# A scan step whose error rows are turned by VectorE, with its rates made a step ahead

**Trace summary.** How to read it: one execution, slowest core, us unless ns; L and a number is a source line. 1 busy time by engine, 2 the same in 40 slices (tenths; PEclk the granted TensorE clock), 3 DMA queues, 4 the chain that set the end, 5 groups by cost and what they waited for, 6 DMA issues and landing times.

```text
span 1310.1 us, 25223 instructions
## 1 busy us (share of the span) xinstructions
PE 1187.4 (91%) x7419; PEld 793.8 (61%) x7419; DVE 815.3 (62%) x3916; ACT 331.3 (25%) x679; POOL 441.8 (34%) x755
## 2 busy tenths in 40 slices
PE   4869999999999999999999999998999999899993
PEld 2336666666666666666666666675666666655552
DVE  5496777677776777777677677754666555542224
ACT  1161212122121221212212122102444444431221
POOL 0004445544455444544445544420111111120112
PEclk9885656556665566566566556579999999979997
DMA  3027000000000000000000000005000000510112
GB/s 125 1 105 292 0 0 0 0 0 0 0 0 0 0 0 0 0 0 0 0 0 0 0 0 0 0 1 210 19 19 18 18 18 0 208 62 17 36 44 73
DMA packets 12392, 41.41 MB, mean 32 GB/s; under 512 B 3073, under 2 KB 6897, under 8 KB 10545
## 3 DMA queue, kind: packets, MB, share of 16 engines
q1 hardware_dynamic: 10256, 35.61, 7.5%
q0 software_dynamic: 2112, 5.51, 1.3%
HBM read 37.38 MB, written 5.56 MB: 33 GB/s over the span
## 4 chain that ended last, share of the span: by engine, by line
PE 70%; DVE 17%; ACT 6%; issue 5%; DMA 2%; POOL 0%; POOLq 0%; DVEq 0%; SPq 0%; ACTq 0%
PE bank L494 14%; PE bank L591 7%; PE bank L530 5%; PE bank L516 5%; PE bank L541 3%; ACT m_b L1292 3%; PE bank L575 3%; PE bank L549 3%; PE bank L484 3%; PE bank L489 3%; PE bank L599 3%; PE bank L762 2%; PE bank L537 2%; PE bank L729 2%; PE bank L787 2%
## 5 line engine op out<-in xcount | busy, mean ns | idle before, releaser
L494 PE MATMUL bank<-m_b,p_bd 128*128 128x128 f32 x904 | 297.4, 457 | 0.5 <-ACT m_b L1292 0.5
L494 PEld LDWEIGHTS bank<-m_b,p_bd 128*128 128x128 f32 x904 | 219.1, 316 | 47.7 <-issue 46.7
L1440 POOL TENSOR_TENSOR outer<-m_g,arena 128x512 f32<-128x512 f32 x112 | 141.1, 1260 | 274.3 <-DVE m_g L947 274.3
L1286 ACT ACTIVATE cols<-cols 128x1 f32<-128x1 f32 x112 | 22.7, 203 | 514.1 <-DVE cols L969 514.1
L541 PE MATMUL bank<-ident,m_g 128*128 128x128 f32 x448 | 144.1, 419 | 0.0
L1447 POOL TENSOR_TENSOR m_g<-m_g,outer 128x384 f32<-128x384 f32 x112 | 123.7, 1104 | 8.8
L1059 DVE TENSOR_REDUCE arena<-bank 112x1 f32<-112x375 f32 x128 | 70.0, 547 | 79.3 <-PE bank L591 78.5
L591 PE MATMUL bank<-tables,arena 128*112 128x375 f32 x256 | 104.6, 492 | 9.3 <-ACT arena L1318 7.1
L541 PEld LDWEIGHTS bank<-ident,m_g 128*128 128x128 f32 x448 | 101.1, 241 | 13.1 <-POOL m_g L1447 9.9
L1466 POOL TENSOR_TENSOR arena<-tables,small 128x448 f32<-128x448 f32 x32 | 29.8, 933 | 219.1 <-PE bank L591 177.2
L1292 ACT COPY m_b<-bank 128x512 f32<-128x512 f32 x112 | 65.6, 586 | 94.1 <-PE bank L541 94.1
(11 more groups left out here) (235 smaller groups left out, 2139.3 us busy)
## 6 DMA issues: line engine op xcount, KB each, us to landing
tables<-in_w_r SPq DMA_DIRECT2D x8, 1536.0 KB, 11.3
arena<-ks_dram SPq DMA_DIRECT2D x4, 1792.0 KB, 11.4
arena<-in_ctx_t SPq DMA_DIRECT2D x8, 375.0 KB, 3.1
rows_dram<-in_c_zero SPq DMA_DIRECT2D x1, 1792.0 KB, 16.5
arena<-rows_dram POOLq DMA_DIRECT2D x14, 128.0 KB, 2.3
out_dram<-w_out POOLq DMA_DIRECT2D x14, 128.0 KB, 2.0
arena<-in_w_shared SPq DMA_DIRECT2D x1, 1536.0 KB, 7.6
mask_i<-in_mask SPq DMA_DIRECT2D x8, 187.5 KB, 3.8
```

The costliest lines, as they stand in the source:

```text
L494: last = mm(st_bank[:, c * P:(c + 1) * P], flat_p, m_b[:, c, :], start=False, stop=False, skip_group_check=True)
L1440: nc.gpsimd.tensor_tensor(outer[:, :, :].rearrange("p c (n b) -> p c n b", b=B), spread(g_a, 2, N), spread(ks_all[:, bass.ds(t, 1), :].rea ...
```

**Timings so far.**

| | before |
|---|---|
| time, median of 3 runs | 1311.77 us (1311.57 to 1313.27) |
| span of the profiled execution | 1310.1 us |
| TensorE busy | 1187.4 us, 91% |
| VectorE busy | 815.3 us, 62% |
| ScalarE busy | 331.3 us, 25% |
| GpSimd busy | 441.8 us, 34% |
| mean granted TensorE clock | 0.733 of full |
| chain that ended last: TensorE, VectorE, ScalarE, issue | 70%, 17%, 6%, 5% |

**Reference program.**

```python
def _newton_schulz(G):
    a, b, c = (3.4445, -4.775, 2.0315)
    X = G.T / (jnp.linalg.norm(G) + 1e-07)
    for _ in range(NS_STEPS):          # NS_STEPS = 1
        A = X @ X.T
        Bm = b * A + c * (A @ A)
        X = a * X + Bm @ X
    return X.T

def step(carry, inp):
    S, m = carry
    xi, ki, qi, di = inp
    eps = di / (1.0 + di * jnp.sum(ki * ki, axis=-1, keepdims=True))
    err = jnp.einsum('bdn,bn->bd', S, ki) - xi
    grad = (eps * err)[..., None] * ki[:, None, :]
    m = BETA * m + grad
    S = S - ALPHA * jax.vmap(_newton_schulz)(m)
    y = jnp.einsum('bdn,bn->bd', S, qi)
    return ((S, m), y)
_, ys = jax.lax.scan(step, (S0, m0), inps)
y = ys.transpose(1, 0, 2) + D * xt
y = y * (zt * jax.nn.sigmoid(zt))
return y @ out_proj_w.T
```

**Patch.** TensorE computes the base terms and the error of a step with output rows grouped by a 32-column block and the four channel tiles side by side, so that VectorE can turn the rows with its 32 x 32 block transpose, straight from PSUM (`turn_e`). The matrix products `minus_x` and `to_inner` are gone. The reciprocal of a step, its eps (now on GpSimd) and x times eps (GpSimd) are made during the step before, in two buffers; g becomes the turned rows times eps, minus that product (two VectorE operations). The product with the gram matrix takes the vector for the error weights as eight more columns (`y_bd`), and w_bd comes from its result in one operation. The polynomial and p_bd move to the next step, behind g; S is updated there in two groups, behind the mg products. All four transposes of m go ahead of the gram product. Saving y moves from VectorE to ScalarE, and gating takes four rows at once. The core of the diff:

```diff
...
-            e_bank, a_bank, mg_bank, sp_bank = bank[0], bank[1], bank[2], bank[4]
+            e_bank, mg_bank, sp_bank = bank[0], bank[2], bank[4]
             g2_bank, st_bank, mt_bank = bank[5], bank[6], bank[7]
             flat_p = p_bd[:, :, :].rearrange("p n b -> p (n b)")
 
             def base_terms(kq_t):
 
-                for c in range(C):
-                    last = mm(e_bank[32 * c:32 * c + kq_t.shape[1], 0:P], kq_t, s_b[:, c, :], start=True, stop=False,
-                              skip_group_check=True)
+                for a in range(C):
+                    last = mm(e_bank[32 * a:32 * a + kq_t.shape[1], 0:P], kq_t, s_b[:, :, 32 * a:32 * a + 32],
+                              start=True, stop=False, skip_group_check=True)
                 last.then_inc(base_ready, 1)
-
-            def minus_x(t):
-                mm(a_bank[:, 0:C * B], neg_ident[:, :], x_a[:, bass.ds(t, 1)].rearrange("p o c b -> p (o c b)"),
-                   start=True, stop=False, skip_group_check=True)
-
-            def to_inner():
-
-                mm(a_bank[:, 0:2 * C * B], e_c[:, :], pick[:, :], start=False, stop=True,
-                   skip_group_check=True).then_inc(a_ready, 1)
 
             def s_update(cs):
                 for c in cs:
@@ -505,6 +500,7 @@
             mm(st_bank[:, :], flat_p, zeros, start=True, stop=False, skip_group_check=True)
             mm(e_bank[:, 0:P], flat_p, zeros[:, 0:P], start=True, stop=True, skip_group_check=True)
             mm(mg_bank[:, 0:P + B], flat_p, zeros[:, 0:P + B], start=True, stop=True, skip_group_check=True)
+            mm(g2_bank[:, 0:N + B], flat_p, zeros[:, 0:N + B], start=True, stop=True, skip_group_check=True)
             base_terms(kq[:, 0, :])
             with pe.Fori(0, L // 2) as i:
                 for par in range(2):
@@ -512,18 +508,10 @@
 
                     pe.wait_ge(mb_ready, LEAD + t)
                     pe.wait_ge(wbd_ready, LEAD + t)
-                    for c in range(C):
-                        last = mm(e_bank[32 * c:32 * c + B, 0:P], w_bd[:, :], m_b[:, c, :], start=False, stop=True,
-                                  skip_group_check=True)
+                    for a in range(C):
+                        last = mm(e_bank[32 * a:32 * a + B, 0:P], w_bd[:, :], m_b[:, :, 32 * a:32 * a + 32], start=False,
+                                  stop=True, skip_group_check=True)
                     last.then_inc(err_ready, 1)
-                    pe.wait_ge(y_saved, LEAD + t)
-                    minus_x(t)
-                    pe.wait_ge(e_copied, t + 1)
-                    to_inner()
-
-                    pe.wait_ge(pbd_ready, LEAD + t)
-                    pe.wait_ge(sb_ready, LEAD + t)
-                    s_update((0,))
 
                     pe.wait_ge(g_ready, t + 1)
                     for c in range(C):
@@ -531,11 +519,14 @@
                                   m_g[:, c, :, :].rearrange("p n b -> p (n b)"), start=True, stop=True,
                                   skip_group_check=True)
                     last.then_inc(mg_ready, 1)
-                    s_update((1, 2))
+
+                    pe.wait_ge(pbd_ready, LEAD + t + 1)
+                    pe.wait_ge(sb_ready, LEAD + t)
+                    s_update((0, 1))
 
                     pe.wait_ge(ur_ready, t + 1)
                     mm(sp_bank[:, 0:N + 1], spread_u[:, :], u_row[:, :], start=True, stop=True).then_inc(spread_ready, 1)
-                    s_update((3,)).then_inc(s_ready, 1)
+                    s_update((2, 3)).then_inc(s_ready, 1)
 
                     def turn_m(c):
                         return nc.tensor.transpose(mt_bank[:, c * P:(c + 1) * P], m_a[c], ident[:, :])
@@ -543,31 +534,26 @@
                     pe.wait_ge(ma0_ready, LEAD + t + 1)
                     turn_m(0)
                     pe.wait_ge(ma_ready, t + 1)
-                    for c in range(1, C - 1):
-                        turn_m(c)
+                    for c in range(1, C):
+                        last = turn_m(c)
+                    last.then_inc(mt_ready, 1)
+
                     pe.wait_ge(bd_ready, t + 1)
-                    mm(g2_bank[:, 0:N], gram_bd[:, :, :].rearrange("p n b -> p (n b)"), gram[:, :],
+                    pe.wait_ge(ybd_ready, t + 1)
+                    mm(g2_bank[:, 0:N + B], gram_bd[:, :, :].rearrange("p n b -> p (n b)"), gram_y[:, :],
                        start=True, stop=True).then_inc(gram2_ready, 1)
-                    turn_m(C - 1).then_inc(mt_ready, 1)
 
                     pe.wait_ge(sb_ready, LEAD + t + 1)
                     pe.wait_ge(now_ready, t + 1)
                     base_terms(now[par][:, F_KQ.start:F_KQ.start + 32])
...
-            e_bank, a_bank, mg_bank, sp_bank, g2_bank = bank[0], bank[1], bank[2], bank[4], bank[5]
-            a_view = a_bank[:, 0:2 * C * B].rearrange("p (e c b) -> p e c b", e=2, c=C)
-
-            def save_y(t):
-                v.tensor_copy(y_a[:, bass.ds(t, 1)].rearrange("p o c b -> p (o c) b"), a_view[:, 1]).then_inc(y_saved, 1)
-
-            with dve.Fori(0, L // 2) as i:
+            e_bank, mg_bank, sp_bank, g2_bank = bank[0], bank[2], bank[4], bank[5]
+
+            def turn_e(par, t):
+                dve.wait_ge(y_saved, LEAD + t - 1)
+                v.transpose(e_t[par][:, :], e_bank[:, 0:P]).then_inc(et_ready, 1)
+
+            def invert(par, t):
+                v.reciprocal(eps[par][:, :], eps_a[:, bass.ds(t, 1)].rearrange("p o c b -> p (o c b)")).then_inc(recip_ready, 1)
+
+            def polynomial(t):
+
+                v.scalar_tensor_tensor(poly[:, :], g2_bank[:, 0:N], r2c, gram, ALU.mult, ALU.add).then_inc(poly_ready, 1)
+                dve.wait_ge(poly_ready, t + 1)
+                v.scalar_tensor_tensor(ns_p[:, :], poly[:, :], r2b, scaled_eye, ALU.mult, ALU.add).then_inc(p_ready, 1)
+                dve.wait_ge(p_ready, t + 1)
+                dve.wait_ge(s_ready, LEAD + t)
+                v.scalar_tensor_tensor(p_bd[:, :, :], spread(ns_p[:, :], 2, B), rneg, block_mask[:, :, :],
+                                       ALU.mult, ALU.mult).then_inc(pbd_ready, 1)
+
+            def step(par, t, last=False):
+                if not last:
+                    invert(1 - par, t + 1)
+                dve.wait_ge(err_ready, t + 1)
+                turn_e(par, t)
+                dve.wait_ge(et_ready, t + 1)
+                dve.wait_ge(eps_ready, t + 1)
+                dve.wait_ge(xe_ready, t + 1)
+                v.tensor_tensor(g_one[:, :, :], e_rows[par][:, :, 0:B], eps[par][:, :].rearrange("p (c b) -> p c b", b=B),
+                                ALU.mult).then_inc(g1_ready, 1)
+                dve.wait_ge(g1_ready, t + 1)
+                v.tensor_tensor(g_a, g_one[:, :, :], x_eps[par][:, :].rearrange("p (c b) -> p c b", b=B),
+                                ALU.subtract).then_inc(g_ready, 1)
+                polynomial(t)
+
+                dve.wait_ge(mg_ready, t + 1)
+                v.tensor_tensor(mg_m[:, :, :], mg_bank[:, 0:P + B].rearrange("p (n b) -> p n b", b=B),
+                                spread(tile_mask[:, :], 1, N + 1), ALU.mult).then_inc(mgm_ready, 1)
+                dve.wait_ge(mgm_ready, t + 1)
+                v.tensor_reduce(u_row[:, :], mg_m[:, :, :], AX.X, ALU.add).then_inc(ur_ready, 1)
+
+                dve.wait_ge(outer_ready, t + 1)
+                v.tensor_tensor(m_a[0], m_a[0], outer[:, 0, :], ALU.add).then_inc(ma0_ready, 1)
+
+                dve.wait_ge(spread_ready, t + 1)
+                dve.wait_ge(now_ready, t + 1)
+                v.tensor_tensor_reduce(junk2[:, :], sp_bank[:, 0:N + 1], now_all[par][:, 0:N + 1], 1.0, 0.0, ALU.mult,
+                                       ALU.add, v_col).then_inc(v_ready, 1)
+                v.scalar_tensor_tensor(gram1[:, :], sp_bank[:, 0:N], now[par][:, F_COL], gram, ALU.mult,
+                                       ALU.add).then_inc(gram1_ready, 1)
+                v.tensor_tensor_reduce(junk[:, :], sp_bank[:, 0:N + 1], now[par][:, F_TRACE], 1.0, trace,
+                                       ALU.mult, ALU.add, trace1).then_inc(trace1_ready, 1)
+                dve.wait_ge(v_ready, t + 1)
+                dve.wait_ge(gram1_ready, t + 1)
+                v.scalar_tensor_tensor(gram, now[par][:, F_ROW], v_col, gram1[:, :], ALU.mult,
+                                       ALU.add).then_inc(gram_ready, 1)
+                dve.wait_ge(trace1_ready, t + 1)
+                v.tensor_scalar(trace, trace1, 0.0, None, ALU.max).then_inc(trace_ready, 1)
+                dve.wait_ge(gram_ready, t + 1)
+                v.tensor_tensor_reduce(junk3[:, :], gram, now[par][:, F_NEXT], 1.0, 0.0, ALU.mult,
+                                       ALU.add, gk_col).then_inc(gk_ready, 1)
+                v.tensor_tensor(gram_bd[:, :, :], spread(gram, 2, B), block_mask[:, :, :], ALU.mult).then_inc(bd_ready, 1)
+                dve.wait_ge(gk_ready, t + 1)
```

(287 more changed lines are left out.)

7 lines of the change are left out of this document (1 added, 6 removed).

**Estimate beforehand.** TensorE was taken to bound the scan, about 760 of 1312 us; 1.10 us of products removed against 1.02 us of new idle time saves 0.08 us in each of 112 steps, 9 us: 1303 us, range 1248 to 1338.

**After the run.** Slower: a run takes 15.3% more time than it did.

The changed kernel takes 1512.55 us (median of 4 runs, 1511.97 to 1516.81) against 1311.71 us before, a ratio of 1.1533 with a 95% interval of 1.1516 to 1.1549. That is 200.84 us more, or 1.79 us in each of the 112 steps.

The account below looks back on a forecast made before the run.

Parts of the forecast that it names:

- The removed products: Minus-x and turning products leave TensorE's queue, freeing 0.57 + 0.53 = 1.10 us a step.
- The way from the error rows to g: From the last error product to g, three dependent VectorE operations leave TensorE waiting about 0.82 us with handovers.
- The wait for p_bd: p_bd is ready 0.77 us after g, mg products end after 0.57: TensorE idles another 0.20 us a step.
- The gain: Half-clock step falls from 7.11 to 7.03 us: 0.08 us times 112 steps, 9 us, if clock rises as often.
- The clock, the rival that was named: With a seventh of each step idle, TensorE's clock no longer rises: costs 26 us, 1338 us; slower given 0.34.
- The opposite rival: Dense products stand together, clock may rise in more steps: 0.5 us saved a step, some 1250 us; faster given 0.46.

**Why the prediction was wrong.**

The prediction was 1303 us, a gain of 9; the changed kernel takes 1512.55 us, 200.84 more than before.

**The main cause.** Two VectorE instructions of the polynomial, ns_p and p_bd, each with two input tensors in SBUF, were moved to where GpSimd runs its outer product and its sum of m. They lasted until the GpSimd instructions ended, or shortly beyond: ns_p 1282 ns instead of 238, p_bd 1066 instead of 351. That is 1.04 + 0.72 = 1.76 us a step and 197 us in 112 steps. Since p_bd stood on the path from g to the update of S, TensorE waited for it 2.10 us a step (98.9 us in 47 waits). The same kernel with poly and ns_p in PSUM, so that each instruction reads one SBUF tensor, ran them in 0.24 and 0.35 us beside the same GpSimd work; the wait for p_bd fell to 0.32 us a step, and the kernel took 1315.4 us, 197 us less. With the tiles left in SBUF and the polynomial put back to the end of a step, where GpSimd's long instructions are over, they took 0.24 and 0.35 us too; the kernel took 1366.85 us, since TensorE then waited 1.48 us a step for g. The old kernel with the polynomial, and the update of S that needs it, moved behind g took 1616.59 us, with the same long instructions (1289 and 1108 ns). So the place beside GpSimd makes the loss, through the operands, and the other parts of the change are not needed for it.

The Trainium skill says this in "SBUF — State Buffer", section "Who interferes with whom": a VectorE instruction with two SBUF inputs contends with a GpSimd instruction that reads SBUF, and the order of issue decides which of the two blocks. The traces agree: ns_p took 1.28 us beside an outer product of 1.26 us, and 0.24 us with one of its inputs in PSUM. They agree on the order too, where the recorded starts lie 0.05 us or more apart: p_bd started 0.08 us behind GpSimd's sum and took 1.07 us, while in the old kernel a VectorE sum with two SBUF tensors started 0.05 us ahead of GpSimd's and took 0.29 us, and GpSimd's took 1.10 us instead of 0.99. No run changed GpSimd's instructions, so that their reads of SBUF are what counts is not shown here.

**Point by point.**

- The removed products: said to free 1.10 us of TensorE a step. About right: with the two tiles in PSUM and all else changed, TensorE was busy 1046.1 us where it was 1187.4, 1.26 us less a step.
- The way from the error rows to g: put at 0.82 us without work for TensorE. Nearly right: 0.89 us, both with and without the collision (40.8 us in 46 waits; 52.4 in 59).
- The wait for p_bd: put at 0.20 us, from 0.35 us for p_bd, its duration at its old place, and 0.19 us for each of the two operations ahead of it, the duration of another VectorE product. This is the step that failed: 2.10 us. At the old place the 0.35 was right and ns_p took 0.24 us; the prediction took such durations as properties of the instructions, and said of GpSimd only that it runs beside TensorE; it never asked what GpSimd does in the new place, though the old timeline showed the outer product starting as soon as g was there.
- The gain: the change was said to be worth 9 us. Even without the collision it is worth nothing: 1315.4 us, a ratio to before of 1.0027 (1.0017 to 1.0037). TensorE's waits were then 1.60 us a step instead of the 1.02 forecast: 0.89 for g, 0.32 for p_bd and 0.39 for w_bd, the last not in the sum at all (0.17 us a step in the old kernel). The freed TensorE time turned into waits for VectorE's chain.
- The clock, the rival that was named: TensorE idle for a part of each step was feared to keep the clock at half. In the changed kernel it did not: the granted clock was 0.56 to 0.60 from 300 to 700 us, about as before (0.58 to 0.60), with TensorE busy 61% of the time instead of 95%. With the two tiles in PSUM it was 0.55 to 0.59. The opposite rival, a clock that rises in more steps than before, did not come true either.

**What to carry to other kernels.**

Before a VectorE instruction is moved, look in the timeline at what GpSimd does in the new place, and count the instruction's SBUF tensors: with two of them, and a GpSimd instruction that starts ahead of it or at the same time, its duration from another place does not hold. A duration several times its usual value that ends with an instruction of another engine points to a wait for that engine and not to work; keeping one of the two inputs in PSUM, where a bank was free, removed it here. And an engine that loses work gains time only if nothing else takes its place as the limit: the products freed, put at 1.10 us a step, bought nothing here, because TensorE then waited for VectorE.

**What the runs showed of the hardware that was not expected.**

The granted clock did not go with TensorE's busy share in these runs: it was 0.56 to 0.60 from 300 to 700 us in the changed kernel, where TensorE was busy 61% of the time, but 0.50 throughout in the old kernel with the polynomial moved, where it was busy 73%. No run here tells why. The second surprise is that a 128 x 16 operation of 0.24 us can take 1.28 us by its neighbour alone, with its recorded start at the start of the neighbour: the profile counts the blocked time as busy. VectorE was busy 1040.4 us with the collision and 862.1 us with the two tiles in PSUM, for the same 3916 instructions.
